# Two-of-eight experts in an eight-layer network: gates applied to the inner products, expert sum kept in PSUM

## The chip, the cores and the metric

The kernel runs on one core of one Trainium2 chip. The metric is device time in microseconds (us), the median of several runs. The core's engines have a queue each and meet through semaphores: PE (TensorE, matrix products into the accumulator memory PSUM), ACT (ScalarE), DVE (VectorE), POOL (GpSimd) and SP (SyncE, which issues most DMAs here).

## The reference

Eight layers follow one another on x, 2 x 1024 tokens of 128 features in float32: attention and feed-forward layers in turn, each behind a layer norm, each added to x. The one that changes is the sixth, a mixture of experts of which every token uses two of eight:

```python
gate_logits = jnp.einsum('bsd,ed->bse', x, Wg)
top_v, top_i = jax.lax.top_k(gate_logits, TOP_K)                 # TOP_K = 2 of 8
mask = jnp.any(top_i[..., :, None] == jnp.arange(NUM_EXPERTS), axis=-2)
gating = jax.nn.softmax(jnp.where(mask, gate_logits, -jnp.inf), axis=-1)
h1 = jnp.einsum('bsd,ehd->bseh', x, W1)                          # 341 hidden, padded to 342 = 3 x 114
h2 = jnp.einsum('bsd,ehd->bseh', x, W2)
hidden = jax.nn.silu(h1) * h2
expert_out = jnp.einsum('bseh,edh->bsed', hidden, W3)
return jnp.einsum('bsed,bse->bsd', expert_out, gating)
```

All eight experts are computed for all tokens, and the gate of an expert that is not chosen is zero.

## The kernel before

Each layer is a function of its own, run behind a barrier; the sixth is `top2_experts`, named f5, after the layer norm n5. It works in units: one expert e and one group g of W = 512 tokens, four groups (NG) per expert, 32 units in all. The 342 hidden features of an expert lie in HT = 3 tiles of HP = 114 partitions.

For one tile i of one unit PE makes two products of 114 x 512 from the transposed tokens `xT`, `up_ps` and `lin_ps` (`up`); ACT takes Silu of the first; DVE multiplies it with the second into `hidden` (`product`). Both PSUM tiles have two buffers, so PE can be two tiles ahead. When the three tiles of a unit are there, `down` multiplies them with W3: `hidden` is the stationary operand, W3 moves, and there are 4 x 3 products of 128 columns, so that the result has tokens on the partitions. There the gate of a token is one number per partition, and DVE's `add` makes x += gate * y in four instructions. PE's order is written by hand: the `down` of a unit stands after the second tile of the next unit, and the last one of an expert directly behind its own tiles.

Ahead of the first `product` DVE works out the gates from the logits in one chain (`logits` to `gating`): 32 comparisons of 128 x 64 give the rank of each expert (`above`, `ties`), then come mask, sum and division. The loop over experts is a hardware loop over four pairs; W1, W2 and W3 of an expert (525 KB) go into one of two buffers, and SP loads the next when the expert two before has been used.

Of the kernel before, what the change touches and what calls it, by code (L numbers as in the profile page):

```python
# [7 lines left out]
ACT = mybir.ActivationFunctionType  # L8
F32 = mybir.dt.float32
# [3 lines left out]
P = 128  # L13
B, S, D = 2, 1024, 128
NT = B * S // P
TB = S // P
W = 512
NG = B * S // W
# [958 lines left out]
def top2_experts(nc, name, x, xT, wg, w1, w2, w3, lower, norm):  # L977

    E, HT, HP = 8, 3, 114
    with Scope(nc, name) as m:  # L980
        wg_sb = m.sb("wg_sb", [P, E])
        lower_sb = m.sb("lower_sb", [P, E, E])
        logits = m.sb("logits", [P, NT, E])
        gating = m.sb("gating", [P, NT, E])
        gate_now = m.sb("gate_now", [P, 2, NT])
# [4 lines left out]
        w12 = m.sb("w12", [P, 2, 2, HT * HP])  # L990
        w3_sb = m.sb("w3_sb", [HP, 2, HT, D])
        silu = m.sb("silu", [HP, 2, W])
        hidden = m.sb("hidden", [HP, 2, HT, W])
        norm([(wg_sb[:], wg), (lower_sb[:], lower.partition_broadcast(P))])
        g_ps = m.ps("g_ps", [P, W])
        up_ps = m.ps("up_ps", [P, 2, W])
        lin_ps = m.ps("lin_ps", [P, 2, W])
        y_ps = m.ps("y_ps", [P, 2, W])
# [3 lines left out]
        weights_in = [m.sem(f"weights_in{r}") for r in range(2)]  # L1002
        up_full = m.sem("up_full")
        lin_full = m.sem("lin_full")
        silu_done = m.sem("silu_done")
        hidden_ready = m.sem("hidden_ready")
        y_full = m.sem("y_full")
        y_free = m.sem("y_free")

        with nc.Block() as block:  # L1010
            @block.sync
            def _(sp):
                def load(e, r):
                    one = bass.ds(e, 1)
                    sp.dma_start(w12[:, r, 0, :], w1[one, :, :].rearrange("a p n -> p (a n)")).then_inc(weights_in[r], 16)
                    sp.dma_start(w12[:, r, 1, :], w2[one, :, :].rearrange("a p n -> p (a n)")).then_inc(weights_in[r], 16)
                    sp.dma_start(w3_sb[:, r, :, :], w3[one, :, :, :].rearrange("a p t n -> p (a t) n")
                                 ).then_inc(weights_in[r], 16)

                load(0, 0)  # L1020
                load(1, 1)
                with sp.Fori(1, E // 2) as pair:
                    for r in range(2):

                        sp.wait_ge(y_full, (2 * pair + r - 1) * NG + 2)
                        load(2 * pair + r, r)

            @block.tensor
            def _(pe):
                for t in range(NT):  # L1030
# [4 lines left out]
                def up(e, r, g, i):  # L1035
                    n = (e * NG + g) * HT + i
                    k = (g * HT + i) % 2
                    for ps, j, full, freed in ((up_ps, 0, up_full, silu_done), (lin_ps, 1, lin_full, hidden_ready)):

                        pe.wait_ge(freed, n + 1)  # L1040
                        nc.tensor.matmul(ps[0:HP, k, :], w12[:, r, j, i * HP:(i + 1) * HP],  # L1041
                                         xT[:, g * W:(g + 1) * W], start=True, stop=True).then_inc(full, 1)

                def down(e, r, g):
                    n = e * NG + g
                    pe.wait_ge(y_free, n + 1)
                    pe.wait_ge(hidden_ready, (n + 1) * HT + 2)
                    for c in range(4):
                        for i in range(HT):
                            mm = nc.tensor.matmul(y_ps[:, g % 2, c * P:(c + 1) * P],  # L1050
                                                  hidden[:, g % 2, i, c * P:(c + 1) * P], w3_sb[:, r, i, :],
                                                  start=(i == 0), stop=(i == HT - 1))
                    mm.then_inc(y_full, 1)

                with pe.Fori(0, E // 2) as pair:
                    for r in range(2):
                        e = 2 * pair + r
                        pe.wait_ge(weights_in[r], 48 * (pair + 1))
                        for g in range(NG):
                            for i in range(HT):  # L1060
                                up(e, r, g, i)
                                if i == 1 and g:
                                    down(e, r, g - 1)
                        down(e, r, NG - 1)

            @block.scalar
            def _(act):
                act.wait_ge(shifted, 1)
                nc.scalar.activation(gating[:], gating[:], ACT.Exp).then_inc(exps_ready, 1)
                with act.Fori(0, E // 2) as pair:  # L1070
                    for r in range(2):
                        for g in range(NG):
                            for i in range(HT):
                                n = ((2 * pair + r) * NG + g) * HT + i
                                k = (g * HT + i) % 2
                                act.wait_ge(up_full, n + 1)

                                act.wait_ge(hidden_ready, n + 1)
                                nc.scalar.activation(silu[:, k, :], up_ps[0:HP, k, :],  # L1079
                                                     ACT.Silu).then_inc(silu_done, 1)  # L1080

            @block.vector
            def _(dve):
                dve.sem_inc(silu_done, 2)
                dve.sem_inc(hidden_ready, 2)
                dve.sem_inc(y_full, 2)
                dve.sem_inc(y_free, 2)
# [32 lines left out]
                nc.vector.tensor_tensor(gating[:], gating[:], stat[:, :, None].to_broadcast([P, NT, E]), ALU.mult)  # L1120
                dve.drain()

                def product(e, g, i):
                    n = (e * NG + g) * HT + i
                    k = (g * HT + i) % 2
                    if i == 0:

                        dve.wait_ge(y_full, e * NG + g + 1)
                    dve.wait_ge(lin_full, n + 1)
                    dve.wait_ge(silu_done, n + 3)  # L1130
                    nc.vector.tensor_tensor(hidden[:, g % 2, i, :], silu[:, k, :], lin_ps[0:HP, k, :],  # L1131
                                            ALU.mult).then_inc(hidden_ready, 1)
# [9 lines left out]
                with dve.Fori(0, E // 2) as pair:  # L1142
                    for r in range(2):
                        e = 2 * pair + r
                        nc.vector.tensor_copy(gate_now[:, r, :],
                                              gating[:, :, bass.ds(e, 1)].rearrange("p t a -> p (t a)"))
                        for g in range(NG):
                            for i in range(HT):
                                product(e, g, i)
                                if i == 2 and g:  # L1150
                                    add(e, r, g - 1)
                        add(e, r, NG - 1)
                        dve.drain()
# [1093 lines left out]
def program(nc, a, out, stages=range(8)):  # L2247
    Scope.SPENT = []
    with Scope(nc, "all") as m:
        x = m.sb("x", [P, NT, D])  # L2250
# [56 lines left out]
        if 5 in stages:  # L2307
            recycle(nc)
            top2_experts(nc, "f5", x, xT_h, a["f5_wg"], a["f5_w1"], a["f5_w2"], a["f5_w3"], a["lower"],
                         normed("n5"))  # L2310
# [77 lines left out]
```

## Time and profile before

| | |
|---|---|
| median of 3 runs | 3820.62 us (3817.3 to 3821.85) |
| profiled execution | 3811.07 us, span 3809.3 us |
| mean granted PE clock | 0.907 of full speed |
| busy PE / DVE / ACT / POOL | 84% / 62% / 47% / 9% of the span |
| layer f5 in the profile | from 2665.0 to 2943.1 us |

The span is the time from the first to the last instruction of the profiled execution; 1.8 us lie around it. Stretches are given in us from the start of the span. In a row of a stretch each busy time is followed by the number of instructions; the DMA share is that of the core's 16 DMA engines taken together, and a granted clock of 1.00 is 2.4 GHz, one of 0.50 is 1.2 GHz. A matrix product in float32 stands as two MATMUL records, and PE's records overlap, so the distance from one start to the next is what it costs.

### The profile page before, as it was taken

How to read it: one execution, taken by the hardware profiler on the slowest of the kernel's cores; microseconds unless marked ns; L12 is line 12 of the kernel's file. 1: busy time of each engine (PE TensorE's matmuls, PEld its weight loads, DVE VectorE, ACT ScalarE, POOL GpSimd, SP SyncE). 2: the span in 40 equal slices, each digit the busy share in tenths (PEclk: the TensorE clock that was granted, in tenths of full speed). 3: DMA queues.
4: the chain of work that ended last, by engine and by line, in shares of the span. 5: the costliest groups of instructions: out<-in, count | busy, mean ns of one | idle time of the engine just before them, and what ended most of it. 6: DMA issues, size and time to landing. Idle time of an engine off the chain costs nothing. (4 is left out here: it accounts for less than half of the span.)

```text
span 3809.3 us, 60417 instructions
## 1 busy us (share of the span) xinstructions
PE 3183.1 (84%) x22101; PEld 1516.1 (40%) x22105; DVE 2374.9 (62%) x4262; ACT 1773.5 (47%) x3301; POOL 328.4 (9%) x503
## 2 busy tenths in 40 slices
PE   5998945589994275834999999998998899999997
PEld 2444312223332164632444444444555444444443
DVE  5774884588885533333766666666434576677676
ACT  2665310257772032411665666665222565666663
POOL 1010000200001535032000000000000000000000
PEclk6998977789997698966999999999999899999998
DMA  3001018310002196043000000000000000000000
GB/s 101 27 27 41 0 44 180 98 51 27 14 1 115 58 257 191 29 122 91 12 12 12 12 11 9 13 12 2 22 17 23 17 12 13 12 7 13 12 12 14
DMA packets 132918, 166.29 MB, mean 44 GB/s; under 512 B 18968, under 2 KB 103976, under 8 KB 130856
## 3 DMA queue, kind: packets, MB, share of 16 engines
q1 hardware_dynamic: 110592, 133.08, 12.1%
q10 hardware_dynamic: 15936, 16.83, 1.6%
q0 software_dynamic: 6144, 12.86, 1.2%
q8 instruction: 183, 3.00, 0.3%
q14 instruction: 63, 0.52, 0.0%
HBM read 103.08 MB, written 42.47 MB: 38 GB/s over the span
## 5 line engine op out<-in xcount | busy, mean ns | idle before, releaser
L903 DVE TENSOR_REDUCE a_neg_max<-a_s_ps 128x1 f32<-128x1024 f32 x512 | 627.0, 1225 | 196.4 <-PE a_s_ps L765 196.1
L765 PE MATMUL a_s_ps<-a_keys,a_q_own 64*128 64x512 f32 x1024 | 557.0, 625 | 42.8 <-issue 32.3
L871 ACT ACTIVATE a_probs<-a_s_ps,a_neg_max 128x1024 f32<-128x1024 f32 x512 | 573.9, 1121 | 12.9 <-DVE a_neg_max L903 12.9
L835 PE MATMUL a_o_ps<-a_probsT,a_values 128*64 128x512 f32 x2048 | 566.7, 617 | 0.0
L913 DVE COPY a_probsT<-a_t_ps 128x512 f32<-128x512 f32 x512 | 354.1, 692 | 333.9 <-PE a_t_ps L848 333.4
L765 PE MATMUL a_s_ps<-a_keys,a_q_swap 64*128 64x512 f32 x1024 | 557.1, 625 | 0.0
L882 ACT COPY a_probsT<-a_t_ps 128x512 f32<-128x512 f32 x512 | 300.0, 586 | 496.0 <-PE a_t_ps L848 489.4
L848 PEld LDWEIGHTS a_t_ps<-all_ident,a_probs 64*128 64x128 f32 x8192 | 295.9, 139 | 419.6 <-issue 414.5
L848 PE MATMUL a_t_ps<-all_ident,a_probs 64*128 64x64 f32 x8192 | 365.7, 229 | 0.4 <-DVE a_probsT L913 0.3
L518 DVE TENSOR_REDUCE a2m_part_max<-a2m_m_ps 128x1 f32<-128x512 f32 x512 | 318.5, 684 | 50.8 <-PE a2m_m_ps L366 46.9
L487 ACT ACTIVATE a2m_probs<-a2m_s_ps 128x512 f32<-128x512 f32 x512 | 265.6, 602 | 132.1 <-PE a2m_s_ps L391 132.1
L518 DVE TENSOR_REDUCE a0m_part_max<-a0m_m_ps 128x1 f32<-128x512 f32 (+3 forms) x384 | 188.6, 551 | 74.7 <-PE a0m_m_ps L366 50.4
L487 ACT ACTIVATE a0m_probs<-a0m_s_ps 128x512 f32<-128x512 f32 (+3 forms) x384 | 169.4, 493 | 129.4 <-PE a0m_s_ps L394 96.9
L835 PEld LDWEIGHTS a_o_ps<-a_probsT,a_values 128*64 128x64 f32 x2048 | 112.8, 135 | 287.4 <-issue 263.6
L366 PE MATMUL a2m_m_ps<-a2m_ks,a2m_qs 72*128 72x512 bf16 x512 | 201.9, 398 | 12.1 <-DMA a2m_qs<-a_q_parts 10.5
L391 PE MATMUL a2m_s_ps<-a2m_qs,a2m_ks 75*128 75x512 bf16 x512 | 193.6, 386 | 9.3 <-DMA a2m_qs<-a2m_shift_parts 6.5
L765 PEld LDWEIGHTS a_s_ps<-a_keys,a_q_own 64*128 64x128 f32 x1024 | 158.2, 193 | 51.2 <-issue 48.9
L806 PEld LDWEIGHTS a_misc<-a_wo_all,a_sums 128*128 128x128 f32 x1024 | 123.9, 191 | 100.3 <-issue 94.1
L927 DVE SCALAR_TENSOR_TENSOR all_x<-a_misc,a_recip,all_x 128x128 f32<-128x128 f32 x512 | 144.3, 344 | 30.5 <-PE a_misc L806 14.4
L765 PEld LDWEIGHTS a_s_ps<-a_keys,a_q_swap 64*128 64x128 f32 x1024 | 158.2, 193 | 0.0
L1131 DVE TENSOR_TENSOR f_hidden<-f_silu,f_lin_ps 114x512 f32<-114x512 f32 x96 | 66.0, 688 | 140.2 <-PE f_lin_ps L1041 139.7
L1079 ACT ACTIVATE f_silu<-f_up_ps 114x512 f32<-114x512 f32 x96 | 57.3, 597 | 201.9 <-PE f_up_ps L1041 194.2
(420 smaller groups left out, 4379.4 us busy)
## 6 DMA issues: line engine op xcount, KB each, us to landing
f1f_gates<-f_fs SPq DMA_DIRECT2D x64, 256.0 KB, 9.7
a_q_swap<-a_q_own SPq DMA_DIRECT2D x64, 256.0 KB
f3q_slots<-f3qt_zeros SPq DMA_DIRECT2D x12, 816.0 KB, 10.8
f3ql_block_rows<-f3q_slots SPq DMA_DIRECT2D x36, 272.0 KB
f3ql_w<-in_f_qkv_w ACTq DMA_DIRECT2D x72, 128.5 KB, 3.0
f3ql_w<-in_f_qkv_w SPq DMA_DIRECT2D x72, 128.5 KB, 3.4
f3q_results<-f3ql_result SPq DMA_DIRECT2D x36, 256.0 KB, 3.9
a0m_ks<-a_k_parts SPq DMA_DIRECT2D x8, 576.0 KB
```

The lines of the kernel that those rows point to most:

```text
L366: mm = nc.tensor.matmul(m_ps[:, i % BANKS, 0:end], qs[u % R][0:ROWS, Q, j, qq * P:(qq + 1) * P], ks[u % R][0:ROWS, j, c * W:c * W + end], ...
L391: mm = nc.tensor.matmul(s_ps[:, i % BANKS, lo:W], ks[u % R][:, j, k * P:(k + 1) * P], qs[u % R][:, Q, j, lo:W], start=True, stop=not diagonal)
L487: nc.scalar.activation(probs[:, t % 2, j, lo:W], s_ps[:, i % BANKS, lo:W], ACT.Exp, scale=SCALE).then_inc(exp_done, 1)
L518: nc.vector.tensor_reduce(part_max[:, h % 2, c, 4 * j + qq:4 * j + qq + 1], m_ps[:, i % BANKS, 0:width(Q, qq, c)], AX_X, ALU.max, negate=T ...
L765: mm = nc.tensor.matmul(s_ps[:, n % 2, half * W:(half + 1) * W], q[half], keys[b][half * DH:(half + 1) * DH, 0 if shared_keys else e, :], ...
L835: mm = nc.tensor.matmul(o_ps[half * DH:(half + 1) * DH, :], values[vb][:, kt, 0:DH] if shared_keys else values[vb][:, kt, e * DH:(e + 1) * ...
L848: mm = nc.tensor.transpose(t_ps[:, half, kt * DH:(kt + 1) * DH], probs[rows, (n - 1) % 4, kt * P:(kt + 1) * P], consts["ident_sb"][rows, r ...
L871: nc.scalar.activation(probs[:, n % 4, :], s_ps[:, n % 2, :], ACT.Exp, bias=neg_max[:, n % 4:n % 4 + 1], accum_out=den[:, at % 4, n % 4:n ...
L882: nc.scalar.copy(probsT[:, group % 2, :, c * P:c * P + DH], t_ps[:, 0, :].rearrange("p (k n) -> p k n", n=DH)).then_inc(moved[0], 1)
L903: nc.vector.tensor_reduce(neg_max[:, n % 4:n % 4 + 1], s_ps[:, n % 2, :], AX_X, ALU.max, negate=True).then_inc(max_ready, 1)
L913: nc.vector.tensor_copy(probsT[:, group % 2, :, c * P + DH:(c + 1) * P], t_ps[:, 1, :].rearrange("p (k n) -> p k n", n=DH)).then_inc(moved ...
L927: last = nc.vector.scalar_tensor_tensor(x[:, t, :], misc[:, c * P:(c + 1) * P], recip[:, Q, c:c + 1], x[:, t, :], ALU.mult, ALU.add)
```

## The change

Gates are now applied to `hidden`, where tokens lie along the row. So the gates have to lie along the row too, the same on 114 partitions: PE transposes `gating` once, ACT copies it out, SP stores it to DRAM as eight rows of 2048 numbers, and then loads each expert's row into all 114 partitions (`gates`, two buffers). DVE's `apply_gates` multiplies the three tiles of a unit (114 x 1536) by it, LATE = 2 units behind the products. `down` now holds W3 stationary and moves `hidden`, three products of 512 columns, and adds up all eight experts in PSUM (`y_ps`, four banks). At the end ACT copies each group's sum out, PE transposes it (`turn_back`) and DVE adds it to x once. `hidden` has four buffers. The 32 comparisons become two of 128 x 1024. Loops are unrolled, and the weights of all experts are loaded at the start.

```diff
-    E, HT, HP = 8, 3, 114
+    E, HT, HP, RING, LATE = 8, 3, 114, 4, 2
...
             def _(sp):
...
-                load(0, 0)
-                load(1, 1)
-                with sp.Fori(1, E // 2) as pair:
-                    for r in range(2):
-
-                        sp.wait_ge(y_full, (2 * pair + r - 1) * NG + 2)
-                        load(2 * pair + r, r)
+                for e in range(E):
+                    sp.dma_start(w12[:, e, 0, :], w1[e]).then_inc(weights_in[e], 16)
+                    sp.dma_start(w12[:, e, 1, :], w2[e]).then_inc(weights_in[e], 16)
+                    sp.dma_start(w3_sb[:, e, :, :], w3[e]).then_inc(weights_in[e], 16)
+                sp.wait_ge(gating_copied, 1)
+                sp.dma_start(gates_dram.rearrange("e t n -> t e n"), gates_turned[:]).then_inc(gates_stored, 16)
+                sp.wait_ge(gates_stored, 16)
+                for e in range(E):
+                    if e >= 2:
+                        sp.wait_ge(gated, (e - 1) * NG)
+                    row = gates_dram[e].rearrange("t n -> (t n)")
+                    sp.dma_start(gates[:, e % 2, :], row[None, :].to_broadcast([HP, B * S])
+                                 ).then_inc(gates_in[e % 2], 16)
...
+                def down(u):
+                    e, g = u // NG, u % NG
+                    pe.wait_ge(gated, u + 1)
+                    for i in range(HT):
+                        mm = nc.tensor.matmul(y_ps[:, g, :], w3_sb[:, e, i, :], hidden[:, u % RING, i, :],
+                                              start=(e == 0 and i == 0), stop=(e == E - 1 and i == HT - 1))
+                    mm.then_inc(down_done, 1)
...
+                for u in range(UNITS):
+                    if u % NG == 0:
+                        pe.wait_ge(weights_in[u // NG], 48)
+                    for i in range(HT):
+                        up(u, i)
+                        if u == 0 and i == 1:
+                            pe.wait_ge(gating_ready, 1)
+                            nc.tensor.transpose(g_ps[:, 0:P], gating[:].rearrange("p t e -> p (t e)"),
+                                                ident[:]).then_inc(gating_turned, 1)
+                    if u > LATE:
+                        down(u - LATE - 1)
+                down(UNITS - 3)
+                down(UNITS - 2)
+                turn_back(0)
+                down(UNITS - 1)
+                for g in range(1, NG):
+                    turn_back(g)
...
-                for t in range(NT):
-                    other = logits[:, t, None, :].to_broadcast([P, E, E])
-                    own = logits[:, t, :, None].to_broadcast([P, E, E])
-                    nc.vector.tensor_tensor(above[:, t, :, :], other, own, ALU.is_gt)
-                    nc.vector.tensor_tensor(ties[:, t, :, :], other, own, ALU.is_equal)
+                other = logits[:, :, None, :].to_broadcast([P, NT, E, E])
+                own = logits[:, :, :, None].to_broadcast([P, NT, E, E])
+                nc.vector.tensor_tensor(ties[:], other, own, ALU.is_equal)
+                nc.vector.tensor_tensor(above[:], other, own, ALU.is_gt)
...
+                def apply_gates(u):
+                    e, g = u // NG, u % NG
+                    if g == 0:
+                        dve.wait_ge(gates_in[e % 2], 16 * (e // 2 + 1))
+                    rows = hidden[:, u % RING, :, :]
+                    nc.vector.tensor_tensor(rows, rows, gates[:, e % 2, None, g * W:(g + 1) * W]
+                                            .to_broadcast([HP, HT, W]), ALU.mult).then_inc(gated, 1)
+
+                for u in range(UNITS):
+                    for i in range(HT):
+                        product(u, i)
+                    if u >= LATE:
+                        apply_gates(u - LATE)
...
-                def add(e, r, g):
-                    dve.wait_ge(y_full, e * NG + g + 3)
-                    for c in range(4):
-                        t = 4 * g + c
-                        last = nc.vector.scalar_tensor_tensor(x[:, t, :], y_ps[:, g % 2, c * P:(c + 1) * P],
-                                                              gate_now[:, r, t:t + 1], x[:, t, :], ALU.mult, ALU.add)
-                    last.then_inc(y_free, 1)
```

In both kernels `up` of tile n waits until ACT has read `up_ps` of tile n - 2, and until DVE has made the product of tile n - 2.

DVE's queue of the changed kernel, from the end of the gate chain on; `f_gates` is the row of gates, `f_lin_ps` the second product:

```order
L1146 TENSOR_TENSOR f_gating<-f_gating,f_stat 128x128
L1155 TENSOR_TENSOR f_hidden<-f_silu,f_lin_ps 114x512 x9
L1163 TENSOR_TENSOR f_hidden<-f_hidden,f_gates 114x1536
L1155 TENSOR_TENSOR f_hidden<-f_silu,f_lin_ps 114x512 x3
L1163 TENSOR_TENSOR f_hidden<-f_hidden,f_gates 114x1536
```

Nine products (units 0 to 2) stand ahead of the first instruction that reads the gates, and the products of unit 3 stand behind it.

PE's queue of the changed kernel at the same place, from the logits (L1045) to the end of unit 0; L1085 is the transposition of the gates:

```order
L1045 MATMUL f_y_ps<-f_wg_sb,all_xT 128x8 x16
L1054 MATMUL f_up_ps<-all_xT,f_w 114x512
L1058 MATMUL f_lin_ps<-all_xT,f_w 114x512
L1054 MATMUL f_up_ps<-all_xT,f_w 114x512
L1058 MATMUL f_lin_ps<-all_xT,f_w 114x512
L1085 MATMUL f_y_ps<-all_ident,f_gating 128x128
L1054 MATMUL f_up_ps<-all_xT,f_w 114x512
L1058 MATMUL f_lin_ps<-all_xT,f_w 114x512
```

Two pairs stand ahead of the transposition, which waits for the finished gates; before, the third `f_up_ps` stood ahead of any wait on DVE.

SP's queue of the changed kernel, from the last expert's weights to the first load of the next layer:

```order
L1029 DMA f_w<-in_f_w 128x342
L1030 DMA f_w<-in_f_w 128x342
L1031 DMA f_w_sb<-in_f_w 114x384
L1033 DMA f_gate_rows<-f_gates_turned 16x8x128
L1039 DMA f_gates<-f_gate_rows 114x2048 x8
L1025 UNCONDITIONAL_BRANCH
```

The store of the gates and their eight loads stand in the same queue behind all 24 weight loads.

## Rows read from the trace of the kernel before

**Rows 1.** Stretch, length, busy (PE, PEld, DVE, ACT, POOL), clock, DMA share, GB/s.

```profile
2790.00:2840.00 50.00, 49.13 (x227) 30.11 (x227) 18.84 (x43) 12.15 (x20) 0.00 (x0) 1.00 0.04 11
```

**Rows 2.** PE alone in order of time: start, us, operation, idle before it.

```profile
2763.40 2.84 PE L1050 MATMUL f_y_ps<-f_w_sb,f_hidden 114*128 114x128 f32 x24
2766.08 1.02 PE L1041 MATMUL f_up_ps<-all_xT,f_w 128*114 128x512 f32 x2
...
2771.23 2.84 PE L1050 MATMUL f_y_ps<-f_w_sb,f_hidden 114*128 114x128 f32 x24
...
2774.77 1.02 PE L1041 MATMUL f_lin_ps<-all_xT,f_w 128*114 128x512 f32 x2
2776.66 2.94 PE L1050 MATMUL f_y_ps<-f_w_sb,f_hidden 114*128 114x128 f32 x24 [0.87 <-DVE f_hidden L1131]
2779.44 1.02 PE L1041 MATMUL f_up_ps<-all_xT,f_w 128*114 128x512 f32 x2
```

**Rows 3.** SP's queue, first and last of six loads that the loop issues.

```profile
2714.86 0.34 SPq L1015 DMA_DIRECT2D f_w<-in_f_w  x1
...
2877.16 0.34 SPq L1015 DMA_DIRECT2D f_w<-in_f_w  x1
```

**Rows 4.** All engines in order of time, where f5 begins.

```profile
2672.99 0.22 DVE L1099 TENSOR_TENSOR f_above<-f_logits 128x64 f32<-128x64 f32 x1
...
2675.87 1.02 PE L1041 MATMUL f_lin_ps<-all_xT,f_w 128*114 128x512 f32 x2
...
2676.72 1.02 PE L1041 MATMUL f_up_ps<-all_xT,f_w 128*114 128x512 f32 x2
...
2677.48 1.23 DVE L1102 TENSOR_TENSOR f_ties<-f_ties,f_lower_sb 128x1024 f32<-128x1024 f32 x1
...
2682.74 0.29 DVE L1120 TENSOR_TENSOR f_gating<-f_gating,f_stat 128x128 f32<-128x128 f32 x1
...
2683.60 1.29 DVE L1131 TENSOR_TENSOR f_hidden<-f_silu,f_lin_ps 114x512 f32<-114x512 f32 x2
...
2684.34 2.05 PE L1041 MATMUL f_lin_ps<-all_xT,f_w 128*114 128x512 f32 x2 [6.59 <-DVE f_hidden L1131]
```

**Rows 5.** Instructions by tile: count, ns min/median/max, first and last start.

```profile
L1583 DVE TENSOR_TENSOR f_early<-f_early,f1f_gates x12: 2291/2292/2293, 597.1 to 670.5; 128x2048 f32<-128x2048 f32 x12
L966 DVE TENSOR_TENSOR f_y<-f_y_ps,f_rows x4: 681/684/691, 3792.9 to 3800.8; 128x512 f32<-128x512 f32 x4
```

**Rows 6.** The end of f5, and four products of 128 columns in another layer.

```profile
2645.09 1.16 PE L806 MATMUL a_misc<-a_wo_all,a_sums 128*128 128x128 f32 x8 [0.68 <-ACT a_sums L892]
...
2938.95 2.94 PE L1050 MATMUL f_y_ps<-f_w_sb,f_hidden 114*128 114x128 f32 x24 [0.87 <-DVE f_hidden L1131]
2941.93 1.12 DVE L1138 SCALAR_TENSOR_TENSOR all_x<-f_y_ps,f_gate_now,all_x 128x128 f32<-128x128 f32 x4 [2.00 <-PE f_y_ps L1050]
```

**Rows 7.** Stretches at that start, columns as in group 1.

```profile
2681.00:2682.00 1.00, 0.00 (x0) 0.00 (x0) 0.83 (x3) 0.00 (x0) 0.00 (x0) 0.71 0.00 0
...
2688.00:2689.00 1.00, 1.00 (x4) 0.45 (x3) 0.00 (x0) 0.60 (x1) 0.00 (x0) 0.87 0.00 0
```

**Rows 8.** Stretches in which weights of f5 move, columns as in group 1.

```profile
2666.00:2666.50 0.50, 0.50 (x4) 0.50 (x4) 0.00 (x0) 0.00 (x0) 0.00 (x0) 0.50 0.66 153
...
2671.00:2671.50 0.50, 0.50 (x4) 0.50 (x4) 0.00 (x0) 0.00 (x0) 0.00 (x0) 0.50 0.33 120
...
2717.50:2718.00 0.50, 0.50 (x3) 0.22 (x2) 0.00 (x0) 0.40 (x1) 0.00 (x0) 1.00 0.31 98
2718.00:2718.50 0.50, 0.50 (x3) 0.25 (x2) 0.25 (x1) 0.00 (x0) 0.00 (x0) 1.00 0.39 147
```

**Rows 9.** DMA issues: count, KB each, median us from issue to landing.

```profile
f_fs<-f_fsT SPq DMA_DIRECT2D x4, 128.0 KB, 2.4
```

**Rows 10.** Two stretches with loads of other layers, columns as in group 1.

```profile
606.00:610.00 4.00, 3.21 (x8) 1.14 (x6) 0.00 (x0) 0.00 (x0) 0.00 (x0) 1.00 1.05 139
...
1199.00:1199.50 0.50, 0.00 (x0) 0.00 (x0) 0.00 (x0) 0.50 (x1) 0.00 (x0) 0.50 1.15 422
```

More of the change, by code:

```diff
@@ L984, in top2_experts @@
         gating = m.sb("gating", [P, NT, E])
-        gate_now = m.sb("gate_now", [P, 2, NT])
+        gates_turned = m.sb("gates_turned", [P, P])
+        gates = m.sb("gates", [HP, 2, B * S])
         above = m.sb("above", [P, NT, E, E])
@@ L1001, in top2_experts @@
         exps_ready = m.sem("exps_ready")
-        weights_in = [m.sem(f"weights_in{r}") for r in range(2)]
+        gating_ready = m.sem("gating_ready")
+        gating_turned = m.sem("gating_turned")
+        gating_copied = m.sem("gating_copied")
+        gates_stored = m.sem("gates_stored")
+        gates_in = [m.sem(f"gates_in{r}") for r in range(2)]
+        weights_in = [m.sem(f"weights_in{e}") for e in range(E)]
         up_full = m.sem("up_full")
@@ L1033, in _ @@
                 mm.then_inc(logits_made, 1)
[L1035 to L1047, printed above, removed]
-                    for c in range(4):
[L1049 to L1064, printed above, removed]
+                def up(u, i):
+                    e, tokens = u // NG, xT[:, u % NG * W:(u % NG + 1) * W]
+                    n = u * HT + i
+                    if n >= 2:
+                        pe.wait_ge(silu_done, n - 1)
+                    nc.tensor.matmul(up_ps[0:HP, n % 2, :], w12[:, e, 0, i * HP:(i + 1) * HP], tokens,
+                                     start=True, stop=True).then_inc(up_full, 1)
+                    if n >= 2:
+                        pe.wait_ge(product_done, n - 1)
+                    nc.tensor.matmul(lin_ps[0:HP, n % 2, :], w12[:, e, 1, i * HP:(i + 1) * HP], tokens,
+                                     start=True, stop=True).then_inc(lin_full, 1)
@@ new lines, in down, with turn_back @@
+                def down(u):
[5 more added lines that the diff above has]
+                    mm.then_inc(down_done, 1)
+                def turn_back(g):
+                    ps = up_ps if g % 2 else lin_ps
+                    pe.wait_ge(product_done, UNITS * HT)
+                    pe.wait_ge(y_moved, g + 1)
+                    for c in range(4):
+                        mm = nc.tensor.transpose(ps[:, g // 2, c * P:(c + 1) * P], yT[:, g % 2, c * P:(c + 1) * P],
+                                                 ident[:])
+                    mm.then_inc(back_full, 1)
@@ L1069, in _ @@
                 nc.scalar.activation(gating[:], gating[:], ACT.Exp).then_inc(exps_ready, 1)
[L1070 to L1080, printed above, removed]
+                for n in range(UNITS * HT):
+                    if n == 2:
+                        act.wait_ge(gating_turned, 1)
+                        nc.scalar.copy(gates_turned[:], g_ps[:, 0:P]).then_inc(gating_copied, 1)
+                    act.wait_ge(up_full, n + 1)
+                    if n >= 2:
+                        act.wait_ge(product_done, n - 1)
+                    nc.scalar.activation(silu[:, n % 2, :], up_ps[0:HP, n % 2, :], ACT.Silu).then_inc(silu_done, 1)
+                for g in range(NG):
+                    act.wait_ge(down_done, UNITS - NG + g + 1)
+                    if g >= 2:
+                        act.wait_ge(back_full, g - 1)
+                    nc.scalar.copy(yT[:, g % 2, :], y_ps[:, g, :]).then_inc(y_moved, 1)
             @block.vector
             def _(dve):
[L1084 to L1087, printed above, removed]
                 dve.wait_ge(logits_made, 1)
@@ L1134, in add @@
-                def add(e, r, g):
-                    dve.wait_ge(y_full, e * NG + g + 3)
-                    for c in range(4):
-                        t = 4 * g + c
-                        last = nc.vector.scalar_tensor_tensor(x[:, t, :], y_ps[:, g % 2, c * P:(c + 1) * P],
-                                                              gate_now[:, r, t:t + 1], x[:, t, :], ALU.mult, ALU.add)
-                    last.then_inc(y_free, 1)
[L1142 to L1153, printed above, removed]
+                nc.vector.tensor_tensor(gating[:], gating[:], stat[:, :, None].to_broadcast([P, NT, E]),
+                                        ALU.mult).then_inc(gating_ready, 1)
@@ new lines, in product @@
+                def product(u, i):
+                    n = u * HT + i
+                    if i == 0 and u >= RING:
+                        dve.wait_ge(down_done, u - RING + 1)
+                    dve.wait_ge(lin_full, n + 1)
+                    dve.wait_ge(silu_done, n + 1)
+                    nc.vector.tensor_tensor(hidden[:, u % RING, i, :], silu[:, n % 2, :], lin_ps[0:HP, n % 2, :],
+                                            ALU.mult).then_inc(product_done, 1)
+                def apply_gates(u):
[5 more added lines that the diff above has]
+                                            .to_broadcast([HP, HT, W]), ALU.mult).then_inc(gated, 1)
@@ new lines, in _ @@
+                for u in range(UNITS):
[3 more added lines that the diff above has]
+                        apply_gates(u - LATE)
+                dve.drain()
+                apply_gates(UNITS - 2)
+                apply_gates(UNITS - 1)
+                for g in range(NG):
+                    ps = up_ps if g % 2 else lin_ps
+                    dve.wait_ge(back_full, g + 1)
+                    tiles = x[:, 4 * g:4 * g + 4, :]
+                    nc.vector.tensor_tensor(tiles, tiles, ps[:, g // 2, :].rearrange("p (c n) -> p c n", n=P), ALU.add)
```

41 lines of the change are left out of this document (15 added, 26 removed).

## The prediction

> **What bounds the kernel now.** I first read f5 by stretches. In its middle PE is busy for 49.13 of 50 us at full clock, DVE for 18.84 and ACT for 12.15 [rows 1]: the layer's length is that of PE's queue. Then PE alone, in order of time. Six products of 512 columns lie between 2766.08 and 2771.23, so one costs 0.858 us; a `down` costs 2.68 (2763.40 to 2766.08) [rows 2]. A unit is 6 x 0.858 + 2.68 = 7.83 us. The last `down` of an expert waits for DVE's product: from the last `f_lin_ps` at 2774.77 to the next expert's first product at 2779.44 there are 4.67 us, of which 0.86 and 2.68 are work, so 1.13 are lost [rows 2]. An expert is then 4 x 7.83 + 1.13 = 32.45 us; SP's queue shows the same, 162.3 us for five experts [rows 3]. Since that holds across the turns of the loop too, unrolling by itself buys nothing.
>
> Around it stand a start, in which PE waits for the gate chain on DVE until 2684.34 [rows 4], and a short end. So three sums are needed, and then the one new thing that PE can wait for.
>
> **Steady state.** In a unit `down` becomes three products of 512 columns. The trace has none that adds up over experts in a bank; the nearest row is `up` with 0.858 us, so a unit is 9 x 0.858 = 7.72 us, and, with the gates' product two units late, PE no longer waits at an expert's end: 30.9 us per expert. 8 x (32.45 - 30.9) = **12.4 us less**. If 512 columns brought nothing (2.68 stays), 3.4 of it would go.
>
> What DVE does more is hidden: a product of 128 x 2048 from SBUF takes 2.29 us [rows 5], so 1.04 ns an element and 0.16 fixed give 1.76 us for 114 x 1536. With three products of 0.69 that is 3.8 us in a unit of 7.72. In PE's order the third product of a unit is made when `down` begins, so the gates' product runs beside `down` and is over before the next unit's first tile needs DVE. It would cost something only above some 3.6 us.
>
> **Start.** The 32 comparisons take 2672.99 to 2677.48, 4.5 us; two of 128 x 1024, at 1.23 as the next instruction of that size [rows 4], take 2.5. The gates are then ready at 2681.0 instead of 2683.03. PE, which before started again behind the first product at 2684.34, now starts at 2681.1, with the transposition (0.3, a quarter of the 1.16 us of four [rows 6]) and with the third `f_up_ps`, which before was made early, at 2676.72. The `f_lin_ps` behind it begins at 2682.3: **2.0 us less**. The clock adds to it. PE idled from 2677.7; the granted clock left 2.4 GHz within the stretch at 2681 and was back in that at 2688 [rows 7], about 3.9 us of work at half speed, 2.0 us lost. Now PE idles for 4.2 us (2676.9 to 2681.1) instead of 6.6. The row had some 3.7 us of idling at full clock, so either can be. If the clock stays, the start gives 4.0; if it falls again, the slow transposition and `up` make it 2.0 in all.
>
> **End.** Before, 1.35 us lie between PE's last product (some 2941.7) and the last `add`, at 2943.05 [rows 6]. Now come a wait of 0.15 (the third-last gates' product ends that much after PE is there), four `turn_back` at 1.16, and one addition of 0.68 [rows 5] with its start, 0.95. ACT's copies lie beside PE's work, that of the last group beside the two `turn_back` ahead of it. 5.75 - 1.35 = **4.4 us more**.
>
> Without any wait for the gates that is 12.4 + 2.0 - 4.4 = 10.0 us less, and 12.0 if the clock stays.
>
> **The new wait.** DVE's ninth product is followed by the first gates' product, which needs the row of expert 0 in 114 partitions: 934 KB. Behind it on DVE stand unit 3's products, and the third `f_lin_ps` of unit 3 needs the first of these. Units 1 and 2 have no `down` yet, 5.15 us each, so unit 3 begins at 2682.3 + 0.86 + 10.3 = 2693.4, and that `f_lin_ps` is due at 2697.7 (2699.8 at the slow start). DVE needs 1.76 + 0.69 before it, so the row must have landed at 2695.3 (2697.4).
>
> When does it land? SP's queue holds the weights of eight experts ahead of it. Two experts' weights move from 2666.0 to 2671.5 [rows 8]: 2.75 us each, so eight take until 2688.0. The store of the gates, ready at 2682.4, is behind them. Such a store lands 2.4 us after its issue [rows 9], of which 1.0 passes before bytes move, so 2689.4. Then SP issues the load, 1.0 until bytes move. For its rate the nearest row is the load of W3, also to 114 partitions: once W1 and W2 are in, 98 and 147 GB/s move at a share of 0.31 and 0.39 of the 16 engines [rows 8], that of about six. I take 130 GB/s, 7.2 us, and 0.4 for the landing: **2698.0**. PE waits 2.7 us if the clock stays, 0.6 if it falls; both leave 9.4 us of gain (12.0 - 2.7 and 10.0 - 0.6), so the clock hardly matters.
>
> A rule of the Trainium skill bears on it: "DMA: Bandwidth & Descriptors", "Why a DMA increments its semaphore by 16 and not by 1", says that a DMA from SP is split over the largest number of engines, up to 16, that divides the outermost sizes of both sides, which for 114 partitions is 6. The trace agrees with its share of 0.31 to 0.39 for W3. Over all 16 engines the load would take less than 3 us by the 422 GB/s of the row below, and PE would not wait.
>
> The bounds of the load: a load that repeats one row in all partitions moved 422 GB/s [rows 10], 2.2 us, no wait, 10.0 to 12.0 us gained. Loads of gates to 32 partitions in the second layer moved 139 GB/s with all 16 engines busy [rows 10]; six sixteenths of that are 52 GB/s, 18 us, a row at 2708.8, a wait of 13.5 us (11.4 with the slow start) and likely another fall of the clock, 2.0: between 1.4 and 3.5 us lost. I take the W3 value, as it goes to the same partitions from rows as plain. Later rows have an expert's 31 us each and are hidden in either case; weights of later experts too, since expert 0's are first in the queue.
>
> **Sum.** 3811.07 - 9.4 = 3801.7 us for the profiled execution. This one ran 9.6 us below the median of the runs shown, so for the median: 3820.62 - 9.4 = **3811.2 us**.
>
> **The rivals.**
> 1. *The gates come late.* The row load runs like the second layer's, and the gain is eaten: 3.5 us more to some 4 less, 3817 to 3824. For it: one source row read 114 times over a few engines; against: 422 GB/s for just that with all partitions. Chance 0.20.
> 2. *`down` does not get cheaper.* With 2.68 a unit the gain is 9.4 - 3.4 = 6.0, 3814.6. For it: no such accumulation in the trace; against: the 0.858 of every `up`. Chance 0.08.
> 3. *Slower: a row load on a single engine.* 422 GB/s at a share of 1.15 are 23 GB/s per engine, so 934 KB take 41 us, more than an expert's 31: DVE waits for every expert, eight loads take 325 us, and with the last expert behind them the layer is about 100 us longer, near 3920. It decides from where the first load takes about 23 us (41 GB/s, two engines): then the wait outgrows the gain by 7.6 us. Against it: W3 goes to the same 114 partitions at 98 to 147 GB/s. Chance 0.07.
>
> **How the numbers follow.** My forecast, the wait of 0 to 4 us with a gain of 8 to 12.5, has 0.62; 0.03 are left for a larger gain. A measurement of this kernel can tell about 0.2%, 7.6 us, from no change. Faster by more holds the forecast and the larger gain: 0.64 with what falls just short; slower by more, rival 3 and a bit of the rest: 0.08; the rest, rivals 1 and 2 mostly: 0.28. The range of 8 in 10 goes from 3807 (a gain of 13.6: clock kept, no wait, a shorter `turn_back`) to 3818.5 (most of rival 1's better half); the forecast's own is 3808 to 3813.
>
> **What would show it.** After: `f_y_ps` with three products 0.858 us apart and a unit of 7.72 us; no PE wait at expert ends; gates ready near 2681; eight row loads with the first landing near 2698 and a PE wait of under 4 us at unit 3's last `f_lin_ps`; four `turn_back` of 1.16 us at the end; f5 some 9 us shorter. The forecast is wrong if the row lands after 2700 or PE waits for gates at a later expert.

## The result, and the profile after

| | before | after | ratio (95% interval) |
|---|---|---|---|
| median of the runs | 3821.23 us (3817.30 to 3824.04) | 3774.89 us (3767.45 to 3777.76) | 0.9887 (0.9867 to 0.9906) |
| profiled execution, span | 3809.3 us | 3765.4 us | |
| f5, from its first memset on POOL to that of the next norm | 290.4 us | 275.0 us | |
| a6, the layer behind f5, measured likewise | 834.9 us | 807.7 us | |
| a4, the layer ahead of f5 | 885.7 us | 885.8 us | |

The kernel became 46 us faster; 9.4 were predicted. One line of this table was not in the prediction at all: a6, whose code the diff doesn't touch, gained 27 us, more than f5 itself.

**f5 after.** The stretch that answers to [rows 1] (columns as there): PE is busy in all of it, DVE for 24.01 instead of 18.84.

```profile
2790.00:2840.00 50.00, 50.00 (x118) 21.19 (x117) 24.01 (x26) 11.34 (x19) 0.00 (x0) 1.00 0.06 23
```

All engines in order of time, from the gate chain to the first `down` (it answers to [rows 2, 4]; start, us, operation, idle before it).

```profile
2669.34 1.22 DVE L1125 TENSOR_TENSOR f_ties<-f_logits 128x1024 f32<-128x1024 f32 x1
2670.47 1.22 DVE L1126 TENSOR_TENSOR f_above<-f_logits 128x1024 f32<-128x1024 f32 x1
...
2677.02 0.29 DVE L1146 TENSOR_TENSOR f_gating<-f_gating,f_stat 128x128 f32<-128x128 f32 x1
...
2677.37 0.33 PE L1085 MATMUL f_y_ps<-all_ident,f_gating 128*128 128x128 f32 x1 [2.99 <-DVE f_gating L1146]
...
2678.03 0.60 SPq L1033 DMA_DIRECT2D f_gate_rows<-f_gates_turned  x1
...
2685.00 0.65 SPq L1039 DMA_DIRECT2D f_gates<-f_gate_rows  x2
...
2692.94 1.76 DVE L1163 TENSOR_TENSOR f_hidden<-f_hidden,f_gates 114x1536 f32<-114x1536 f32 x1 [2.50 <-DMA f_gates<-f_gate_rows]
...
2695.35 1.11 PE L1058 MATMUL f_lin_ps<-all_xT,f_w 128*114 128x512 f32 x2 [1.35 <-DVE f_hidden L1155]
...
2696.30 2.74 PE L1065 MATMUL f_y_ps<-f_hidden,f_w_sb 114*128 114x512 f32 x6
```

The two comparisons are short, PE waits 2.99 us for the gates' transposition, and the one new wait is there: 1.35 us at unit 3's last `f_lin_ps`, behind a row of gates that came 2.5 us late for DVE. From then on a `down` starts every 7.73 us (2696.30, 2704.03) and PE waits for nothing until the end of the layer, where the lines that answer to [rows 6] stand.

```profile
2912.71 8.03 PE L1065 MATMUL f_y_ps<-f_hidden,f_w_sb 114*128 114x512 f32 x18
...
2920.58 0.60 PE L1074 MATMUL f_lin_ps<-all_ident,f_yT 128*128 128x128 f32 x4
...
2921.02 2.74 PE L1065 MATMUL f_y_ps<-f_hidden,f_w_sb 114*128 114x512 f32 x6
...
2923.59 0.60 PE L1074 MATMUL f_up_ps<-all_ident,f_yT 128*128 128x128 f32 x4
2924.03 0.60 PE L1074 MATMUL f_lin_ps<-all_ident,f_yT 128*128 128x128 f32 x4
...
2925.02 0.63 PE L1074 MATMUL f_up_ps<-all_ident,f_yT 128*128 128x128 f32 x4 [0.39 <-ACT f_yT L1112]
2925.69 0.69 DVE L1178 TENSOR_TENSOR all_x<-all_x,f_up_ps 128x512 f32<-128x512 f32 x1 [0.17 <-PE f_up_ps L1074]
```

A `turn_back` takes 0.44 us (2920.58 to 2921.02, 2923.59 to 2924.03), and the layer ends at 2926.38. From its first weight load (2663.57 now, 2665.00 before) it lasts 262.8 us for 278.05 before: 15.2 less.

**a6 before and after.** In a6 every engine runs a hardware loop over the six middle pairs of heads (`all_steps`, L701; a4 uses the same function). POOL copies one set of weights per turn of it, so its copies show how long a turn takes. Before, POOL in order of time:

```profile
3077.38 0.29 POOL L726 COPY a_w_now<-a_wq_all 128x128 f32 x1 [89.63 <-PE a_misc L744]
3179.34 0.29 POOL L726 COPY a_w_now<-a_wq_all 128x128 f32 x1 [101.67 <-PE a_misc L744]
3281.46 0.29 POOL L726 COPY a_w_now<-a_wq_all 128x128 f32 x1 [101.82 <-PE a_misc L744]
```

After, the same:

```profile
3059.63 0.30 POOL L726 COPY a_w_now<-a_wq_all 128x128 f32 x1 [89.62 <-PE a_misc L744]
3155.24 0.30 POOL L726 COPY a_w_now<-a_wq_all 128x128 f32 x1 [95.31 <-PE a_misc L744]
3250.87 0.30 POOL L726 COPY a_w_now<-a_wq_all 128x128 f32 x1 [95.34 <-PE a_misc L744]
```

The first turns took 102 us, the later ones 99 to 101; now each takes 95.6. Over the five returns of the loop these copies give 6.3, 6.5, 4.9, 3.4 and 5.2 us more before than after, 26.3 of the 27. Where in a turn it lies, PE alone shows. Before, around a return:

```profile
3166.61 0.71 PE L848 MATMUL a_t_ps<-all_ident,a_probs 64*128 64x64 f32 x16
3170.62 1.21 PE L765 MATMUL a_s_ps<-a_keys,a_q_own 64*128 64x512 f32 x1 [3.30 <-issue]
...
3172.63 2.07 PE L744 MATMUL a_misc<-all_xT,a_w_now 128*128 128x512 f32 x2
3174.64 1.92 PE L835 MATMUL a_o_ps<-a_probsT,a_values 128*64 128x512 f32 x4
3176.48 0.71 PE L848 MATMUL a_t_ps<-all_ident,a_probs 64*128 64x64 f32 x16
```

After, around a return:

```profile
3148.74 0.72 PE L848 MATMUL a_t_ps<-all_ident,a_probs 64*128 64x64 f32 x16
3149.29 0.66 PE L765 MATMUL a_s_ps<-a_keys,a_q_own 64*128 64x512 f32 x1
...
3150.31 1.13 PE L744 MATMUL a_misc<-all_xT,a_w_now 128*128 128x512 f32 x2
3151.37 1.08 PE L835 MATMUL a_o_ps<-a_probsT,a_values 128*64 128x512 f32 x4
```

Before, PE stands for 3.30 us at the return, and the releaser is "issue": no engine and no transfer that the profile knows. Then the same instructions take 2.07 for 1.13 and 1.92 for 1.08. The stretches of before over that time say why (columns as in [rows 1]).

```profile
3165.00:3167.00 2.00, 2.00 (x20) 0.61 (x18) 1.72 (x2) 1.46 (x3) 0.00 (x0) 1.00 0.00 0
...
3171.00:3173.00 2.00, 2.00 (x5) 0.50 (x4) 0.26 (x1) 0.00 (x0) 0.00 (x0) 0.50 0.03 8
3173.00:3175.00 2.00, 2.00 (x4) 0.43 (x5) 0.97 (x1) 0.26 (x1) 0.00 (x0) 0.50 0.00 0
3175.00:3177.00 2.00, 2.00 (x20) 0.52 (x18) 0.00 (x0) 0.34 (x1) 0.00 (x0) 0.66 0.00 0
3177.00:3179.00 2.00, 2.00 (x14) 0.58 (x8) 1.53 (x2) 1.69 (x3) 0.00 (x0) 1.00 0.00 0
```

The granted clock falls to 1.2 GHz in the wait and stays there for some 5.5 us of work, so about 2.8 us are lost on top of the 3.3 (an estimate: half of 5.5). At the fourth return, which costs 3.4 us, the clock stays up.

What moves during the wait is in the list of DMA queues. PE's queue of instruction packets (packets, MB, share), in the stretch 2980 to 3700, before:

```profile
q8 instruction: 60, 0.98, 0.6%
```

and after:

```profile
q8 instruction: 17, 0.28, 0.2%
```

A packet is 16 KB. Before, eight to ten of them move in every turn of the loop that follows a return: one starts inside the wait shown above (at 3167.8, for 1.3 us), the next at 3171.2, when PE has just gone on. After, none moves from 3155 to 3537. a4, by the same function, shows the five waits in both kernels (14.7 us in sum after).

**Theory A**: PE's instructions come in packets of 16 KB, some 256 instructions each (worked out from a trace below). A loop whose packets are all still in PE's instruction memory returns at once; one whose packets are not fetches all of them again at every return, and PE stands until the first is there. The change wrote f5 out, which moved a6's loop by 582 instructions, to where it stays. **Theory B**: a6 gained from something else that the change leaves behind (its buffers, its transfers, its data). **Theory C**: chance of the clock.

For the experiments I counted PE's instructions in the programs, a plain float32 product as four, a transposition as two, all else as one. a6's loop is then 1778 instructions, 6.95 packets, and it begins at 20143 before and at 20725 after, which is 175 and 245 modulo 256. The traces agree: a steady turn in the trace of after has 840 product records, 840 weight loads and 98 other instructions of PE, 1778 in all, and in the written-out kernel before (below) 12825 instructions of PE start between the first and the last of 51 packets, 256.5 to a packet. Only differences of these places matter, since where the count starts is not known.

### The profile page after: what moved, and what is told of

Same layout as the page of the kernel before. It is cut to its first block and busy times, and to the rows that moved or that the text cites. A ratio compares the mean times of both kernels' runs of the same rounds, so it can differ in the third digit from the quotient of the medians.

```text
span 3765.4 us, 58759 instructions
## 1 busy us (share of the span) xinstructions
PE 3169.7 (84%) x21542; PEld 1463.5 (39%) x21546; DVE 2394.5 (64%) x4132; ACT 1770.7 (47%) x3303; POOL 328.1 (9%) x503
## 5 line engine op out<-in xcount | busy, mean ns | idle before, releaser
L765 PE MATMUL a_s_ps<-a_keys,a_q_own 64*128 64x512 f32 x1024 | 554.8, 622 | 25.3 <-issue 14.7
L806 PE MATMUL a_misc<-a_wo_all,a_sums 128*128 (+1 forms) x1024 | 148.3, 288 | 2.7 <-ACT a_sums L892 2.7
L391 PE MATMUL a0m_s_ps<-a0m_qs,a0m_ks 75*128 75x512 bf16 (+3 forms) x384 | 128.3, 343 | 18.4 <-DMA a0m_qs<-a0m_shift_parts 16.3
```

The costliest lines, as they stand in the source:

```text
L391: mm = nc.tensor.matmul(s_ps[:, i % BANKS, lo:W], ks[u % R][:, j, k * P:(k + 1) * P], qs[u % R][:, Q, j, lo:W], start=True, stop=not diagonal)
L765: mm = nc.tensor.matmul(s_ps[:, n % 2, half * W:(half + 1) * W], q[half], keys[b][half * DH:(half + 1) * DH, 0 if shared_keys else e, :], ...
L806: mm = nc.tensor.matmul(misc[:, c * P:(c + 1) * P], sums[:, at % 2, c * P:(c + 1) * P], rhs, start=True, stop=True)
```

## The experiments

**Move a6's loop by nothing else than its place.** The edit puts empty instructions (`drain`) ahead of a6's first projection, on PE in `wide_attention`, 70 in the kernel before and 100 in the kernel after:

```diff
+                for _ in range(70 if shared_keys else 0):
+                    pe.drain()
                 pe.wait_ge(weights_now, 1)
```

> The kernel before with 70 empty instructions (drains) on TensorE ahead of a6's first projection, where TensorE waits for n6 anyhow. They put a6's loop at the same place modulo 256 instructions as in the kernel after (256 instructions of 64 bytes are one 16 KB packet of the instruction queue). Theory A (a6 gained 27 us because its loop body now lies so that it stays in TensorE's instruction memory): the instruction queue moves no packet in a6's steady loop (9 per iteration before), the waits of 3.2 to 3.4 us at each return of the loop are gone, an iteration takes 95.3 us for 102, a6 takes 808 us for 835, the kernel 3794 us (3790 to 3798). Theory B (a6 gained from what f5's change left behind: its data, its place in SBUF, its transfers): 3821 us, the waits stand. Theory C (chance of the clock): 3821 us, with a6 between 808 and 835 by the clock alone.

Measured: 3793.84 us beside 3816.46 for the kernel before on that chip, ratio 0.9952 (0.9933 to 0.9970). In that trace, PE's longest waits in 2960 to 3720 (what, releaser: us in all, times, longest):

```profile
PE a_misc L749 <- issue: 5.9, 1, 5.9
PE a_s_ps L765 <- DMA a_q_swap<-a_q_own: 5.0, 1, 5.0
```

None at the loop's return, 16 instruction packets for 60, and a6 at 813.1 us: 5.4 more than the 807.7 of the kernel after, which the empty instructions account for, as PE stands at them for 5.9 us at its start (the first line). 70 instructions that do nothing won 22.6 us.

> The kernel after with 100 empty instructions (drains) on TensorE ahead of a6's first projection: the loop body of a6 starts at another place (89 instead of 245 modulo 256 by a count of the program's instructions). Theory A: the waits of 3.2 to 3.4 us at a6's loop returns come back with 8 or 9 packets of the instruction queue per iteration, a6 takes 835 us, the kernel 3802 us (3798 to 3806); f5's own 15 us stay gained. Theory B and C: 3775 us, no wait at the returns.

Measured: 3808.95 us, 0.9977 (0.9958 to 0.9996). a6 takes 838.6 us, f5 keeps its gain (277.3), 61 packets move, and the waits are back:

```profile
PE a_s_ps L765 <- issue: 15.2, 5, 3.5
```

The median lies 3 us above the range that A named, its a6 4 us above: the empty instructions again, at which PE stands for 8.0 us. B and C fall with this pair: the same f5 with another place of a6's loop loses the gain, another f5 with that place has it.

**Take the loop away.** In `all_steps`, for PE alone:

```diff
-            with engine.Fori(1, HEADS // 2 - 1) as hp:
-                pair(hp, False, False)
+            for hp in range(1, HEADS // 2 - 1):   # PE; the others keep Fori
+                pair(hp, False, False)
```

> The kernel before with TensorE's loop over the six middle pairs of heads written out, in a4 and in a6 (the other engines keep their loops). No loop, so no return: theory A expects a4's five waits of 3.0 to 3.4 us and a6's five gone together with the slow clock behind each, 27 us in each layer, 3821 - 54 = 3767 us (3760 to 3775). Against it: if instructions that run straight on arrive too slowly, small waits at every 256 instructions, 7 per iteration, would eat this; with a wait of 1 us each 2 x 6 x 7 = 84 us more, 3850 us.

Measured: 3760.88 us, 0.9865 (0.9843 to 0.9886). a4 864.5 us, a6 807.5, no wait of PE on "issue" in either. The packets of 2980 to 3700 in that trace:

```profile
q8 instruction: 51, 0.84, 0.5%
```

Nearly as many as before, and PE shows no wait at any of them. So it isn't the fetching in order that costs, it is the fetching behind a return.

> The kernel after with the same loops of TensorE written out in a4 and in a6. Theory A: a6 is as in the kernel after (808 us), a4 loses its five waits as well, 3775 - 27 = 3748 us (3742 to 3756); and against the unrolled kernel before 15 to 19 us remain, which is what the change of f5 is worth by itself. Theory B: f5's change still gives a6 its 27 us beyond what unrolling gives, so the two unrolled kernels differ by some 44 us.

Measured: 3747.99 us, 0.9823 (0.9793 to 0.9854); a4 864.4, f5 275.6, a6 808.0 us. The two written-out kernels differ by 13 us (3760.88 and 3747.99), in the profiles 12.2: a6 takes the same in both. So apart from where it puts a6's loop the change is worth 12 to 16 us: f5 alone is 15.5 us shorter in these two profiles, and the layers ahead of f5, which are the same code, happened to take 2.2 us longer in the second.

**How wide is the place?** The same empty instructions in the kernel before, 54 and 86 of them.

> The kernel before with 54 empty instructions of TensorE ahead of a6, 16 fewer than in the run with 70. The loop of a6 counts 1778 instructions, 6.95 packets of 256. Theory A1 (only a body that lies within seven packets stays, one more being fetched behind it: a place some 15 instructions wide out of 256): 54 misses it, five waits of 3.2 to 3.4 us at the returns, 8 or 9 packets of the instruction queue per iteration, a6 near 835 us. Theory A2 (eight packets may be in use, so most places fit): no wait, a6 near 808 us plus up to 5 us that the empty instructions take at its start.

Measured, in one execution (3827.93 us, the kernel before beside it 3814.31): a6 849.3 us, 59 packets, and at each return a second wait (PE's waits, 2960 to 3720):

```profile
PE a_s_ps L765 <- issue: 15.9, 5, 3.4
PE a_misc L744 <- issue: 7.5, 5, 2.1
```

> The same with 86 empty instructions, 16 more than 70. Theory A1: 86 misses the place as well, the waits stand, a6 near 835 us plus up to 6 us at its start. Theory A2: no wait, a6 near 808 us plus up to 6 us. Where one of 54 and 86 stays and the other doesn't, the place is wider than 15 and its edge lies between.

Measured, in one execution (3816.61 us): a6 828.4 us, 33 packets, and two waits instead of five or none:

```profile
PE a_s_ps L765 <- issue: 9.3, 2, 4.7
```

They stand at the second and the fourth return; the first, third and fifth pass without a packet. Neither theory had foreseen a place that holds every second time. With the other kernels the places are:

| place of a6's loop, modulo 256 | kernel | waits at returns | packets, 2980 to 3700 |
|---|---|---|---|
| 175 | before | 5 | 60 |
| 229 | before, 54 empty instructions | 5, and 5 second ones | 59 |
| 245 | before, 70; after | 0 | 16; 17 |
| 5 (261) | before, 86 | 2 | 33 |
| 21 (277) | after, products for transpositions (below) | 5 | 60 |
| 89 | after, 100 | 5 | 61 |
| 112 | before, f5 written out (below) | 5 | 59 |

A loop that never waits was seen at 245 alone (at two places 512 instructions apart, 20213 and 20725), and at 229, 16 less, and at 261, 16 more, it waits at some return. So the place is less than 32 of 256 wide, which rules out A2. A1, nearly seven packets in use and one being fetched behind them, allows a width of 15 and fits; but it had 86 wait at every return, and the waits at every second one stay unexplained. The exact width was not measured.

**What a `turn_back` costs by its form.**

```diff
-   nc.tensor.transpose(ps[:, g // 2, c * P:(c + 1) * P], yT[:, g % 2, c * P:(c + 1) * P], ident[:])
+   nc.tensor.matmul(ps[:, g // 2, c * P:(c + 1) * P], yT[:, g % 2, c * P:(c + 1) * P], ident[:],
+                    start=True, stop=True)
```

> The kernel after with the last turn of the sum back to tokens done by plain float32 products with the identity in place of transpositions. The prediction priced four transpositions at 1.16 us a group from a row of plain products; in the trace after a group took 0.44 us. If the price is that of the form of the instruction, a group now takes 0.9 to 1.2 us, f5's end comes 1 to 3 us later (two of the four groups lie behind the last down projection). If it is the place (an empty pipe, a high clock), 0.44 us stands. The 16 products count 32 instructions more, so theory A1 also expects a6's waits at the returns back (835 us); theory A2 leaves them out (808 us).

Measured, in one execution (3806.39 us, f5 278.7): PE and DVE at the end of f5 in that trace:

```profile
2930.05 1.06 PE L1074 MATMUL f_up_ps<-all_ident,f_yT 128*128 128x128 f32 x8
...
2930.95 1.06 PE L1074 MATMUL f_lin_ps<-all_ident,f_yT 128*128 128x128 f32 x8
...
2933.10 0.69 DVE L1178 TENSOR_TENSOR all_x<-all_x,f_up_ps 128x512 f32<-128x512 f32 x1 [0.37 <-PE f_up_ps L1074]
```

A group takes 0.90 us and shows eight records for four; from the end of the last `down` to the end of the layer it is 3.74 us for 2.79, and one more group, 0.46 longer, lies ahead of it: 1.4 in all. The granted clock is 1.00 there in both traces, so it is the form that sets the price. a6 is at 839.3 us with five waits: the 32 instructions more have moved its loop off its place.

**A later need for the first gates**, on the written-out kernel after.

```diff
-    E, HT, HP, RING, LATE = 8, 3, 114, 4, 2
+    E, HT, HP, RING, LATE = 8, 3, 114, 5, 3
```

> The kernel after with a4 and a6 written out on TensorE, and the gates applied three units behind the inner products instead of two (a ring of five buffers for four), so that the first gates are wanted some 5 us later. If the 1.4 us that TensorE waited in the kernel after is the wait for the first row of gates, it goes: f5 273.5 to 275 us instead of 275 to 277, the kernel 3741 to 3750 us. If the store and the loads of the gates are slower still than the wider ring allows, a wait of DVE for the row of gates stands and TensorE waits behind it; if the wait is another one, 275 to 277 us and no change.

Measured, in one execution: 3748.09 us, f5 277.3 us, no wait of PE for the gates' row; but the written-out kernel with two units, 275.6 us, had none either (DVE waited 0.18 us there). Its f5 is 1.7 us longer, about what a fallen clock costs in the other pairs (1.6, below). The stretch behind the gate chain with two units, and with three (columns as in [rows 1]):

```profile
2657.90:2661.90 4.00, 2.61 (x7) 1.24 (x8) 2.83 (x7) 0.86 (x2) 0.00 (x0) 1.00 0.44 156
```

```profile
2658.00:2662.00 4.00, 2.58 (x5) 1.16 (x6) 2.32 (x6) 0.86 (x2) 0.00 (x0) 0.78 0.46 164
```

Three units late gain nothing that could be seen. PE's wait of 1.5 us behind the row of gates stands in the first profile of the kernel after alone. The four other profiles with this f5 have none; in them the logits products took 6.96 or 6.97 us instead of 4.74, and the weights, which move beside them, had 2.2 us more to get in.

**Write out f5 alone**, in the kernel before.

```diff
-                with pe.Fori(0, E // 2) as pair:
+                for pair in range(E // 2):
```

> The kernel before with TensorE's loop over the four pairs of experts in f5 written out and nothing else; the loop of a6 then starts at 112 modulo 256 by a count of the instructions, where 245 stayed and 175, 89 and 21 did not. Theory A1 (f5's 15 us are its new products, and writing out matters only by where it puts a6's loop): f5 takes 289 to 291 us as before (its loop of 613 instructions shows no wait at a return), a6 835 us with five waits, the kernel as the kernel before within 10 us. Rival (writing f5 out is itself worth something in f5 or in a6): f5 below 287 us or a6 below 825 us.

Measured: 3815.83 us, ratio 1.0002 (0.9986 to 1.0018); f5 290.7, a6 832.2 us with five waits. Writing f5 out is worth nothing in f5, and in a6 only if the loop happens to land well.

**The two kernels side by side.**

> The kernel after once more, unchanged, beside the written-out one on one chip. All theories: 0.986 to 0.991 of the kernel before, a6 near 808 us, f5 275 to 277.5 us.

Measured: 3777.83 us, 0.9891 (0.9868 to 0.9914); a6 808.3, f5 277.3, a4 893.2.

> The kernel after with a4 and a6 written out on TensorE, once more beside the kernel after. Theory A: a4 864 us for 886 in the kernel after, a6 as there: 20 to 24 us below the kernel after, 0.980 to 0.985 of the kernel before.

Measured: 3746.03 us, 0.9810 (0.9790 to 0.9830); a4 864.3, f5 275.8, a6 804.5. On the same chip that is 32 us below the kernel after, more than the 20 to 24 expected, since a4 took 893 us there; a4's waits (PE, 1800 to 2600) in the kernel after are the 14.7 us of

```profile
PE a_s_ps L765 <- issue: 14.7, 5, 3.0
```

and the written-out one has none. This is the best version: it beats both.

## Why the prediction was wrong, step by step

- **The sum is the step that failed.** "3820.62 - 9.4 = 3811.2 us" takes f5's balance for the kernel's, as if nothing behind f5 could change, and "unrolling by itself buys nothing" was concluded from f5's own turns alone. In f5 that sentence holds (1.0002 with f5 written out). It doesn't hold for the next loop on PE. The trace of before had the sign in it: ten waits of 2.9 to 3.4 us with the releaser "issue" at the returns of a4 and a6, and an instruction queue that moved 183 packets. I hadn't asked what they were, nor whether the edit moves them. a6's 27.2 us are shown to come from its place by the pair of kernels with 70 and 100 empty instructions. They are luck: at 229 and 277 all five waits stand, at 261 two. Without them the mean gain of f5, 13.9 us (below), would have made some 3807 us, the lower end of the range.
- The Trainium skill ("Runtime: NRT & Kernel Launch", "Instruction fetch mechanics") has the mechanism: PE's instruction memory holds 2048 instructions, filled in order in blocks of 16 KB, and a taken branch to a target that isn't in the window of two blocks has to wait for a fetch, which it gives as one reason for full unrolling. The packets of 16 KB, the waits of some 3 us at the returns and the written-out kernels agree. The window differs: here a loop of nearly seven packets returned without any fetch, and the measurement decides.
- **Steady state, right.** A unit takes 7.73 us (7.72 predicted), its `down` 2.58 (2696.30 to 2698.88), so rival 2 is out; there is no wait at an expert's end, and the gates' product takes 1.75 us (1.76) and is hidden beside `down`. Eight experts gain 12.2 us (12.4 predicted).
- **Start, right in size; the clock goes either way.** The chain from logits to gates is 2.07 us shorter. From the copy of the logits to the end of unit 1's second tile DVE and PE took 18.60 us (2672.05 to 2690.65) and take 14.28 (2668.40 to 2682.68), 4.3 less, beside 4.0 predicted for a kept clock. But that clock is not the change's to give: in the same kernel run again it fell behind the gate chain (0.76, then 0.50), as in the kernel after with 100 empty instructions. Those two have an f5 of 277.3 us, the two written-out ones, with the clock kept, 275.6 and 275.8: the clock is worth some 1.6 us, where the prediction let the wait for the gates cancel it. Another 2.2 us of the first profile are not the change's either: the 32 logits products took 4.74 us for 6.97, as the clock fell later; the kernel before with 70 empty instructions shows 4.76 as well, the kernel after with 100 shows 6.96.
- **The new wait, too long.** The row landed at 2692.9 instead of 2698.0, because the weights were in at some 2684 instead of 2688; the load itself took 7.9 us (8.6 predicted), 147 and 164 GB/s at a share of 0.35 and 0.39 in the stretches 2687 to 2693. PE lost 1.5 us instead of 2.7, and nothing in the four other profiles. The rule of six engines, "DMA: Bandwidth & Descriptors" in the Trainium skill, agrees with that share; rivals 1 and 3 are out.
- **End, mis-sized.** I priced `turn_back` at 1.16 us from a row of plain products; a transposition has one record where a product has two, and four take 0.44 (four plain products take 0.90 from one start to the next). From the last products to the last addition 3.4 us lie instead of the 5.75 predicted; 2.0 us more than before, not 4.4.

With the sizes measured in the first profile the change's own sum in f5 is 12.2 + 4.3 - 1.5 - 2.0 = 13.0 us, and with the 2.2 of the logits it is the 15.2 measured there. Six profiles with the old f5 have 289.1 to 291.2 us (mean 290.1), the five with the new one as it stands 275.0 to 277.3 (mean 276.2): 13.9. And a6: the three profiles with five waits and no empty instructions have 832.2 to 839.3 us (mean 835.5), the kernel after 807.7 and 808.3: 27.5. The 41 us together lie between the 39 of one comparison (3816.78 to 3777.83) and the 46 of the other.

## What to carry to other kernels

When an edit changes how many instructions an engine has, read the waits on "issue" in every later loop of that engine and the instruction packets per turn; a long loop (1778 instructions here) can win or lose 3 to 6.5 us at each return by its place alone, and an unrelated edit will be credited with it. Writing such a loop out on the engine concerned takes the returns away: a4 took 863.5 to 864.5 us in every written-out version, 885 to 893 otherwise, and a6 804.5 to 808.0, no more than with a loop in the good place. To judge an edit, compare stage by stage and undo the shift, as with the empty instructions, before believing the total.

## What the runs showed of the hardware

- A return of PE's loop at which packets are fetched again: 2.9 to 4.7 us of standing still, eight to ten packets of 16 KB per turn, and at four of the five returns of before a granted clock of 1.2 GHz for 3 to 6 us of the work behind it; 26.3 us over the five.
- Nearly the same number of packets fetched in straight order (51 for 60) cost PE no wait; there a packet went with 256.5 of PE's instructions.
- 70 empty instructions (`drain`) held PE for 5.9 us and made the layer 5.4 us longer, although PE was expected to be waiting there anyhow; 54, 86 and 100 held it for 4.8, 7.0 and 8.0 us.
- A loop 16 instructions behind the good place (261 for 245) fetched at every second return only.
- Four float32 transpositions of 128 columns in a row take 0.44 us, the same as plain products with the identity 0.90, both at 2.4 GHz.
